# ScalarE takes part of the query spreading, three stacking transfers and half of the masked features; Pool's order and waits change

**Profiler page.** One profiled execution on the slowest core, in us unless ns is written; L12 is line 12 of the kernel. 1 busy time (PEld: TensorE's weight loads), 2 busy tenths in 40 slices (PEclk: granted clock), 3 DMA queues, 4 the chain that ended last, 5 costly groups with the idle time before them and its releaser, 6 DMA issues.

```text
span 584.4 us, 12136 instructions; the slowest of 8 cores (575.2 to 584.4 us)
## 1 busy us (share of the span) xinstructions
PE 495.8 (85%) x4068; PEld 367.6 (63%) x4068; DVE 369.9 (63%) x1276; ACT 311.1 (53%) x892; POOL 244.6 (42%) x475
## 2 busy tenths in 40 slices
PE   2388999678788859999999999789788999998785
PEld 1265667444555647887878888457555868876562
DVE  6399899529746463654636556745757566655776
ACT  1198999713111226565555554535377666774633
POOL 5473511167623270908055100542147564544254
PEclk9999999978978868999999999999999999998999
DMA  7832100030000020412010000000000000000000
GB/s 183 238 79 74 41 16 1 2 101 1 1 1 3 1 54 1 148 63 56 1 46 11 2 1 2 0 1 2 0 1 3 0 2 2 2 2 2 0 11 27
DMA packets 22524, 17.25 MB, mean 30 GB/s; under 512 B 3632, under 2 KB 21184, under 8 KB 21952
## 3 DMA queue, kind: packets, MB, share of 16 engines
q1 hardware_dynamic: 21648, 16.10, 9.7%
q10 hardware_dynamic: 816, 0.39, 0.3%
HBM read 9.67 MB, written 0.52 MB: 17 GB/s over the span
## 4 chain that ended last, share of the span: by engine, by line
PE 64%; DVE 15%; ACT 9%; issue 6%; POOL 3%; DMA 1%; ACTq 1%; DVEq 0%; POOLq 0%
PE banks L1500 8%; PE banks L2234 4%; PE banks L1518 4%; PE banks L2264 4%; PE banks L2217 4%; PE banks L1737 3%; PE banks L1508 3%; PE banks L2243 3%; PE banks L524 3%; PE banks L2276 3%; PE banks L1535 2%; PE banks L2220 2%; PE banks L688 2%; PE banks L537 2%; PE banks L1034 2%
## 5 line engine op out<-in xcount | busy, mean ns | idle before, releaser
L1997 POOL TENSOR_SCALAR r_pt<-r_pt,c_share 128x128 f32<-128x128 f32 (+1 forms) x128 | 52.9, 425 | 83.3 <-DVE c_share L2120 83.2
L1283 ACT ACTIVATE r_prob<-banks,r_nmax 128x256 f32<-128x256 f32 x128 | 51.5, 485 | 51.8 <-DVE r_nmax L1388 51.8
L1388 DVE TENSOR_REDUCE r_nmax<-banks 128x2 f32<-128x512 f32 x64 | 41.2, 685 | 47.3 <-PE banks L1508 44.1
L322 ACT ACTIVATE a_prob<-a_sc,a_nmax 128x256 f32<-128x256 f32 x128 | 55.8, 505 | 17.5 <-DVE a_nmax L406 17.5
L1500 PE MATMUL banks<-r_kt,r_spread 128*128 128x256 f32 x256 | 61.4, 383 | 0.0
L120 POOL TENSOR_SCALAR root<-moments 128x2 f32<-128x2 f32 x32 | 6.1, 191 | 129.6 <-DVE moments L153 117.4
L2031 ACT ACTIVATE r_pt<-r_pt,c_nmax 128x128 f32<-128x128 f32 (+1 forms) x128 | 56.6, 450 | 0.0
L406 DVE CUSTOM_DVE_ANT_0 a_sc<-banks,a_bias 128x256 f32<-128x256 f32 x128 | 48.0, 417 | 12.4 <-PE banks L514 11.9
L1500 PEld LDWEIGHTS banks<-r_kt,r_spread 128*128 128x128 f32 x256 | 46.9, 193 | 5.5
L524 PE MATMUL banks<-ident,a_prob 128*128 128x128 f32 x256 | 39.5, 278 | 7.7 <-ACT a_pt L330 3.1
L2111 DVE CUSTOM_DVE_ANT_0 r_pt<-banks,c_mask 128x128 f32<-128x128 f32 (+1 forms) x128 | 37.1, 353 | 10.6 <-PE banks L2234 10.1
(11 more groups left out here) (261 smaller groups left out, 1174.1 us busy)
## 6 DMA issues: line engine op xcount, KB each, us to landing
a_bias<-in_a_bias SPq DMA_DIRECT2D x4, 1024.0 KB, 9.8
r_stack<-r_parts SPq DMA_DIRECT2D x48, 64.0 KB
a_stack<-a_parts SPq DMA_DIRECT2D x42, 64.0 KB
x_stream<-in_x SPq DMA_DIRECT2D x4, 128.0 KB, 5.4
g_w<-in_g_w SPq DMA_DIRECT2D x1, 512.0 KB, 3.9
c_wq<-in_c_wq SPq DMA_DIRECT2D x1, 512.0 KB, 4.8
c_wk<-in_c_wk SPq DMA_DIRECT2D x1, 512.0 KB, 5.7
c_wv<-in_c_wv SPq DMA_DIRECT2D x1, 512.0 KB, 6.5
```

The source lines that it names most:

```text
L322: ins = act.activation(prob[:, at, qt, :], sc[:, at, qt, :], ACT.Exp, bias=nmax[:, at, qt:qt + 1], scale=-1.0)
L1283: ins = act.activation(prob[:, s % 4, i, :], ps_s[:, s % 4, i * SEQ:(i + 1) * SEQ], ACT.Exp, bias=nmax[:, s % 4, i:i + 1], scale=-1.0)
L1997: ins = pool.tensor_scalar(prob[:, at, span], prob[:, at, span], 0.0, share[:, at, t:t + 1], ALU.add, ALU.mult)
```

**Timings so far.**

- median of 3 runs: 599.51 us (583.96 to 604.14)
- profiled execution, its own time: 586.22 us
- its span, slowest core: 584.4 us
- spans of the 8 cores: 575.2 to 584.4 us
- PE busy: 495.8 us (85%)
- DVE busy: 369.9 us (63%)
- ACT busy: 311.1 us (53%)
- POOL busy: 244.6 us (42%)
- chain that ended last, by engine: PE 64%, DVE 15%, ACT 9%, issue 6%, POOL 3%

**Task.**

```python
def _L0_attn_b_ref(x, ...):                  # stage b, 16 heads of 8
    q = jax.nn.relu(q) + FEATURE_EPS
    k = jax.nn.relu(k) + FEATURE_EPS
    kv = jnp.cumsum(jnp.einsum('bhld,bhle->bhlde', k, v), axis=2)
    k_cum = jnp.cumsum(k, axis=2)
    num = jnp.einsum('bhld,bhlde->bhle', q, kv)
    den = jnp.maximum(jnp.einsum('bhld,bhld->bhl', q, k_cum)[..., None], DEN_EPS)
    out = num / den
...
def _L1_attn_a_ref(x, ...):                  # stage r, 16 heads of 8
    E = rel_emb[rel_idx]
    scores = (jnp.einsum('bnqd,bnkd->bnqk', Q, K) + jnp.einsum('bnqd,qkd->bnqk', Q, E)) * inv_sqrt_d
    attn = jax.nn.softmax(scores, axis=-1)
    out = jnp.einsum('bnqk,bnkd->bnqd', attn, V)
```

**Modification.** In stage r, for batch 0, VectorE spreads heads 0 to 7 and ScalarE heads 8 to 15, and ScalarE issues three of the twelve stacking transfers. In all batches PE waits for the stack behind the first key products and no longer ahead of them. In stage b ScalarE makes two of the four masked query tiles, with a scaled copy of the mask as bias, and Pool makes the other two before the key tile. Pool takes the root for the experts' tile 3 ahead of the features of batch 0 and normalises that tile behind them. The large memsets of Pool are cut into pieces.

```diff
...
     nc = c["nc"]
     sp, pool, act, dve, pe = nc.sync, nc.gpsimd, nc.scalar, nc.vector, nc.tensor
     B, last = c["batches"], c["last"]
-    NS = 4
+    NS, BY_ACT = 4, 2
     KV = DH + 1
     sb = lambda name, shape, dt=F32: ctx.enter_context(nc.sbuf_tensor("b_" + name, shape, dt))
     sem = lambda n: nc.alloc_semaphore("b_" + n)
     wq, wk, wv, wo, bv, bk_row, bo = (sb(n, [P, D]) for n in ("wq", "wk", "wv", "wo", "bv", "bk_row", "bo"))
     bqk, own, causal, mine = sb("bqk", [P, 2]), sb("own", [P, NH * KV]), sb("causal", [P, P]), sb("mine", [P, NS])
+    mine_eps = sb("mine_eps", [P, NS])
     xh, xt = sb("xh", [P, TPB, D]), sb("xt", [P, 2, SEQ])
     raw = sb("raw", [P, 2, SEQ])
     k_all, qz = sb("k_all", [P, 2, SEQ]), sb("qz", [P, 2, NS, SEQ])
...
     ps_qk, ps_xt = c["psum"][:, 7], c["psum"][:, 7, 0:SEQ]
     weights, n_weights = sem("weights"), 16 * 11
-    preset, set_before = c["preset"], c["preset_before"]["b"]
+    preset, set_before, scaled = c["preset"], c["preset_before"]["b"], c["scaled"]
     xh_done, xt_ps, xt_sb, qk_ps, v_ps, raw_done, qk_sb, v_sb, kn_sum, kn_done, kv_ps, kv_sb = (
         sem(n) for n in ("xh_done", "xt_ps", "xt_sb", "qk_ps", "v_ps", "raw_done", "qk_sb", "v_sb", "kn_sum", "kn_done",
                          "kv_ps", "kv_sb"))
...
     def features(n):
         u = n % 2
         pool.wait_ge(weights, n_weights)
-        pool.wait_ge(raw_done, n + 1)
+        pool.wait_ge(raw_done, 2 * n + 1)
         if later(n, 2):
             pool.wait_ge(av_done, NG * (n - 1))
-        pool.tensor_scalar(k_all[:, u, :], raw[:, 1, :], FEATURE_EPS, 1.0, ALU.add, ALU.mult)
-        for m in range(NS):
-            ins = pool.tensor_scalar(qz[:, u, m, :], raw[:, 0, :], FEATURE_EPS, mine[:, m:m + 1], ALU.add, ALU.mult)
-        ins.then_inc(qk_sb, 1)
+        for m in range(BY_ACT, NS):
+            pool.tensor_scalar(qz[:, u, m, :], raw[:, 0, :], FEATURE_EPS, mine[:, m:m + 1], ALU.add, ALU.mult)
+        pool.wait_ge(raw_done, 2 * n + 2)
+        pool.tensor_scalar(k_all[:, u, :], raw[:, 1, :], FEATURE_EPS, 1.0, ALU.add, ALU.mult).then_inc(qk_sb, 1)
     def copy_xt(n):
...
         act.wait_ge(weights, n_weights)
         act.wait_ge(qk_ps, n + 1)
         if later(n):
-            act.wait_ge(qk_sb, n)
-        act.activation(raw[:, 0, :], ps_qk[:, 0:SEQ], ACT.Relu, bias=bqk[:, 0:1])
+            act.wait_ge(qk_sb, 2 * n)
+        act.activation(raw[:, 0, :], ps_qk[:, 0:SEQ], ACT.Relu, bias=bqk[:, 0:1]).then_inc(raw_done, 1)
         act.activation(raw[:, 1, :], ps_qk[:, SEQ:2 * SEQ], ACT.Relu, bias=bqk[:, 1:2]).then_inc(raw_done, 1)
+        act.wait_ge(raw_done, 2 * n + 1)
+        act.wait_ge(scaled, 2)
+        if later(n, 2):
+            act.wait_ge(av_done, NG * (n - 1))
+        for m in range(BY_ACT):
+            ins = act.activation(qz[:, n % 2, m, :], raw[:, 0, :], ACT.Identity, bias=mine_eps[:, m:m + 1], scale=mine[:, m:m + 1])
+        ins.then_inc(qk_sb, 1)
     def copy_out(n, half):
         act.wait_ge(av_done, n * NG + 2 * half + 2)
...
         act.activation(att_t[:, :], ps_at, ACT.Copy).then_inc(at_sb, 1)
     def act_start():
+        act.wait_ge(weights, n_weights)
+        act.mul(mine_eps[:, :], mine[:, :], FEATURE_EPS).then_inc(scaled, 1)
         copy_xt(0)
         relu_qk(0)
         copy_xt(1)
...
     def transpose_x(n):
         pe.wait_ge(xh_done, n + 1)
         if later(n):
-            pe.wait_ge(raw_done, n)
+            pe.wait_ge(raw_done, 2 * n)
         for t in range(TPB):
             ins = pe.transpose(ps_xt[:, t * P:(t + 1) * P], xh[:, t, :], c["ident"][:, :])
         ins.then_inc(xt_ps, 1)
...
         u = n % 2
         if k == 0:
-            pe.wait_ge(qk_sb, n + 1)
+            pe.wait_ge(qk_sb, 2 * n + 2)
             if n == 0:
                 pe.wait_ge(kv_sb, 1)
         if k >= 2 or later(n):
...
             sp.dma_start(dst[:, :], w[src]).then_inc(weights, 16)
         sp.dma_start(table32, w["table"]).then_inc(weights, 16)
+    HIGH = Q_PART.count(0)
+
+    def stack_term(engine, n, t, side):
+        engine.dma_start(stack[term_rows(t, side), n % 2], parts[:, Q_PART[t], side, :]).then_inc(stacked, 16)
+
     def stack_up(n):
         sp.wait_ge(q_sb, n + 1)
         if later(n, 2):
...
             if Q_PART[t]:
                 sp.wait_ge(parts_done, 2 * n + Q_PART[t])
             for side in range(2):
-                sp.dma_start(stack[term_rows(t, side), n % 2], parts[:, Q_PART[t], side, :]).then_inc(stacked, 16)
+                if later(n) or t >= HIGH or side == 0:
+                    stack_term(sp, n, t, side)
+
+    def act_stack_up():
+
+        act.wait_ge(preset, set_before + 5)
+        act.wait_ge(q_sb, 1)
+        for t in range(HIGH):
+            stack_term(act, 0, t, 1)
     def sync_all(others):
         sp.wait_ge(preset, set_before + 5)
...
     def preset_buffers():
         pool.memset(split_q[:, :, :], 0.0).then_inc(preset, 1)
         pool.memset(parts[:, 0], 0.0).then_inc(preset, 1)
-        pool.memset(va[:, :, :, :, :], 0.0).then_inc(preset, 1)
-        pool.memset(stack[:, 0], 0.0).then_inc(preset, 1)
+        for u in range(2):
+            for t in range(TPB):
+                ins = pool.memset(va[:, u, t], 0.0)
+        ins.then_inc(preset, 1)
+        for h in range(0, NH, 4):
+            ins = pool.memset(stack[:, 0, h:h + 4], 0.0)
+        ins.then_inc(preset, 1)
         pool.wait_ge(preset, set_before + 4)
         pool.memset(va[:, :, :, :, DH:DH + 1], 1.0).then_inc(preset, 1)
     def preset_second_stack():
         pool.wait_ge(table_done, 1)
-        pool.memset(stack[:, 1], 0.0).then_inc(preset, 1)
+        for h in range(0, NH, 4):
+            ins = pool.memset(stack[:, 1, h:h + 4], 0.0)
+        ins.then_inc(preset, 1)
     def split(engine, n):
...
         engine.tensor_tensor(lo, rest[:, :, :], mid, ALU.subtract).then_inc(parts_done, 1)
         spread_out(engine, n)
+    BY_DVE = 8
+
     def spread_out(engine, n):
-        engine.tensor_tensor(spread[:, n % 2], qt[:, :].rearrange("p (t q o) -> p q o t", t=TPB, o=1).broadcast_to([P, P, NH, TPB]),
-                             own[:, :].rearrange("p (o h t) -> p o h t", o=1, t=1).broadcast_to([P, P, NH, TPB]),
+        heads = NH if later(n) else BY_DVE
+        engine.tensor_tensor(spread[:, n % 2, :, 0:heads, :],
+                             qt[:, :].rearrange("p (t q o) -> p q o t", t=TPB, o=1).broadcast_to([P, P, heads, TPB]),
+                             own[:, 0:heads].rearrange("p (o h t) -> p o h t", o=1, t=1).broadcast_to([P, P, heads, TPB]),
                              ALU.mult).then_inc(spread_done, 1)
+
+    def act_spread_out():
+
+        act.wait_ge(q_sb, 1)
+        for h in range(BY_DVE, NH):
+            ins = act.activation(spread[:, 0, :, h, :], qt[:, :].rearrange("p (t q) -> p q t", t=TPB), ACT.Copy, scale=own[:, h:h + 1])
+        ins.then_inc(spread_done, 1)
     def scale_bias():
...
         if part == 0:
             act.wait_ge(qk_ps, n + 1)
             if later(n):
-                act.wait_ge(spread_done, n)
+                act.wait_ge(spread_done, n + 1)
                 act.wait_ge(parts_done, 2 * n)
             copy_split(split_q)
         else:
...
     def act_start(ending, side):
         copy_xt(0)
         ending()
-        act.wait_ge(scaled, 2)
+        act.wait_ge(scaled, 3)
         act.wait_ge(preset, set_before + 5)
         copy_q(0, 0)
         copy_q(0, 1)
         copy_k(0)
+        act_stack_up()
         copy_xt(1)
+        act_spread_out()
         side()
         exps(0, 0)
         exps(0, 1)
...
     def scores(n, visit):
         u, h = n % 2, n * STEPS + 2 * visit
         if visit == 0:
-            pe.wait_ge(stacked, STACK * (n + 1))
-            pe.wait_ge(spread_done, n + 1)
+            pe.wait_ge(spread_done, n + 2)
             pe.wait_ge(qk_sb, n + 1)
         if h >= 4:
             pe.wait_ge(e_done, h - 2)
...
                 q0 = (2 * s + i) * UQ
                 pe.matmul(ps_s[:, s % 4, i * SEQ:(i + 1) * SEQ], spread[:, u, q0:q0 + UQ].rearrange("p q h t -> p (q h t)"),
                           kt[:, u, :], start=i == 0, stop=False)
+        if visit == 0:
+            pe.wait_ge(stacked, STACK * (n + 1))
         for s in (2 * visit, 2 * visit + 1):
             for i in range(2):
                 q0 = (2 * s + i) * UQ
...
             for n in range(2):
                 f["up"]["root"](n)
                 b["norm"](n)
+            a["up"]["root"](3, twice=True)
             b["features"](0)
-            f_ready(3, a["up"])
+            f["norm"](3)
             b["features"](1)
             pool.wait_ge(a["up"]["summed"], B)
             r["preset_buffers"]()
...
             def in_b_first(s):
                 if s == 0:
                     pe.wait_ge(b["kv_sb"], 1)
-                    pe.wait_ge(b["raw_done"], 2)
+                    pe.wait_ge(b["raw_done"], 4)
                 if s < f["PHASES"]:
                     f_pair(1, s)
```

(2 more changed lines are left out.)

**Effect.** Faster: a run takes 1.5% less time than it did.

The changed kernel takes 0.9845 of the time before, with a 95% interval of 0.9814 to 0.9876. On some 584 us that is 9.1 us less (7.2 to 10.9), where 3.9 us had been forecast. Its median is 590.61 us (575.35 to 594.96, 5 runs) against 599.51 us (583.87 to 604.14, 5 runs). Both medians lie high because three of the five runs of either kernel had one die at a lower clock; the ratio is taken without these, so from two runs after the change.

What follows compares the result with a forecast made beforehand. PE was taken to bound the rest of the kernel, with Pool on the chain where the change acts. 2.2 + 1.2 + 0.5 = 3.9 us off 586.22 gave about 582 us, range 575 to 597.

Steps and rivals of the forecast that it cites:

- One batch's scores wait 2.2 us for Pool's tiles, half of the tiles gives back 1.2 us: Stage b: scores wait 2.2 us for Pool's masked tiles; moving half the tiles to ScalarE should give back about 1.2 us.
- Spreading by halves gives 2.2 us: Start of stage r: with 8 of 16 heads VectorE needs about half, so Pool and PE go on about 2.2 us earlier.
- The stalls of VectorE beside Pool's memsets go, worth 0.5 us: Stage b: VectorE freed by up to 3 us, but PE and ScalarE have their own chain, so 0.5 us counted.
- Transfers on ScalarE and the later wait for the stack give nothing more: Stage r: no further gain, as the twelve transfers were issued by 216.0, 7 us before the scores.
- The rest of the kernel keeps its length: Outside the places changed in stages b and r: PE bounds the kernel there, and its length does not change.

**Why the direction was right and the size less than half.**

The kernel became 9.1 us faster (ratio 0.9845, interval 0.9814 to 0.9876), and the prediction was 3.9 us. **The main cause is the masked query tiles of stage b: with ScalarE making two of the four, and nothing else changed, the kernel took 0.9894 of the time (0.9864 to 0.9924), 6.2 us less, while the wait that the prediction priced is only 1.0 us shorter. Most of the rest is TensorE's clock**, which spends less time at half speed when PE waits less: over all runs that the ratio uses it averaged 0.9694 with this part alone and 0.9606 before, some 10 us less at half clock.

- *One batch's scores wait 2.2 us for Pool's tiles, half of the tiles gives back 1.2 us.* Right for the wait: from the first ReLU to the scores of batch 2 it is 2.78 us instead of 3.80. But it was not the only wait of PE that Pool's work on the tiles made: in the opening of stage b, PE waited 1.0 to 1.7 us for a normalised tile of the experts on 6 of the 8 cores before, and on no core longer than 0.3 us after the change. The sum had no term for it.
- *Spreading by halves gives 2.2 us.* Right, and so was the mechanism. Pool's 2-column operation beside VectorE's spreading took 4.25 us before and 2.35 us after, as long as VectorE's instruction, and PE's wait for the experts' tile fell from 4.48 to 2.08 us. With this part alone the kernel took 0.9965 of the time (0.9941 to 0.9988), 2.0 us less. The Trainium skill, in "SBUF — State Buffer", section "SBUF: two separate sides", calls the port pair shared by VectorE and Pool "an **exclusive lock**, not a bandwidth split"; a Pool instruction of two columns that lasts as long as the 4.41 us spreading beside it agrees.
- *The stalls of VectorE beside Pool's memsets go, worth 0.5 us.* Right within the measurement. A cast and a key step of 3.10 and 3.09 us became 1.22 and 0.52 us, and with the memsets in pieces alone the kernel took 0.9982 of the time (0.9962 to 1.0002), about 1 us less. This part, in which Pool also takes the experts' root earlier, and the masked tiles open the same place: each alone removed PE's wait for the experts' tile in the opening, and the stretch from the first copy of b_xt to the second of b_ot is 29.1 us before, 28.4 with this part alone, 27.2 with the masked tiles alone and 27.3 with the whole change.
- *Transfers on ScalarE and the later wait for the stack give nothing more.* Nothing else can be told: these alone gave 0.9978 (0.9952 to 1.0004), with the start of stage r up to its first scores 17.9 us long as before.
- *The rest of the kernel keeps its length.* **This is the step that failed.** The sum had durations at the clock that the trace happened to show and no term for a clock that changes with the waits. From the first b_xt copy to the first scores of stage r a core spent on average 34.1 us at half clock (1.2 GHz instead of 2.4) before and 20.2 us after.

What half clock costs is seen where neither order nor waits changed, from the sixth to the seventh copy of b_ot. In all eight profiled kernels, 64 cores, this stretch lasts 11.0 us on cores with none of it at half clock, 12.6 to 12.7 us with 3.4 us of it, and 14.2 us with 6.8 us. That is 0.47 us for each microsecond at half clock. A group of its matmuls on core 1, before and after:

```profile
183.56 3.40 PE L688 MATMUL banks<-f_xt,f_w1s 128*128 128x256 f32 x8
```

```profile
181.33 1.97 PE L688 MATMUL banks<-f_xt,f_w1s 128*128 128x256 f32 x8
```

The middle of the stage, from the second copy of b_ot to the last of b_att_t, fell from 52.2 to 48.1 us, by 4.1 us, and its time at half clock from 11.2 to 4.0 us. In its first part, up to the fourth copy of b_ot, cores with no half clock take 15.2 us where Pool makes all four masked tiles and 14.0 us where it makes two: 1.2 us by the work itself. The other 2.9 us go with the 7.2 us less at half clock, at 0.40 us each. For the whole way to the first scores the parts can only be estimated. Straight lines through length against half-clock time, for the 8 cores before and the 8 after and with one slope in each stretch, give 3.4 us direct (0.8 in the opening of stage b, 1.1 in its middle, 1.5 at the start of stage r) and 5.1 us by the clock (1.0, 3.0 and 1.2), of 8.5 us. The middle is the surest; in the opening the points scatter by about 0.5 us, and at the start of stage r much of the removed wait was itself at half clock, so some of the 1.2 us there is the wait: spreading by halves alone shortened this stretch by 2.4 us.

That the clock follows the wait, and is not chance, rests above all on two kernels: the one with the masked tiles alone, above, and one in which five extra Pool operations made the wait of batch 2 1.8 us longer in the new kernel. This brought falls of the clock back 37 to 43 us behind the first b_xt copy on 5 of 8 cores, after none, lowered the granted clock, averaged over the runs that the ratios use, from 0.9688 to 0.9622, and cost 6.4 us (ratio to before 0.9954 against 0.9845). A third kernel supports it at this place only. Six extra matmuls ahead of the wait for batch 2 in the old kernel, with the tiles ready no earlier, left none of these falls on 8 cores, against 13 on 32 with that wait unfilled, and the kernel took 0.9966 of the time (0.9946 to 0.9985). But its granted clock averaged 0.9611, as before, and its mean core was only 0.3 us shorter: the slowest core gained, and the total time at half clock did not fall. The Trainium skill, in "TensorE: Matmul & The Clock Gate", section "Part 1: The HAM clock gate (the "warmup" mystery)", says that "the default state is throttled, and activity releases the throttle"; the fall of the granted clock to 0.5 behind a PE that was busy for 2.74 of 5 us, and its stay at 1.00 behind 4.19 us on the same core with the wait filled, agree.

What stays open: how much of the longer wait's 6.4 us is chance, since a stretch that it cannot reach also had 2.2 us more at half clock, and the time of the changed kernel rests on two runs; why the filled wait left the total time at half clock as it was; and how the gain divides between the wait of batch 2 and the one in the opening. ScalarE's share and Pool's new order of the tiles were not tried apart.

**What to carry to other kernels.**

Where PE is busy for most of the time but not all, price a removed wait twice: by its length, and by the time at half clock that follows it in the trace. Here 1.8 us more of a wait in front of dense work cost 6.4 us. The rows that tell are the granted clock behind the wait, on all cores and in several runs, not on one: a change can take the falls away at one place and leave the total as it was. If a wait cannot be shortened, it may be worth a try to put work into it that nobody needs: six such matmuls made the slowest core of this kernel about 2 us faster, and the mean core hardly at all.

**What the hardware did that was not expected.**

- With PE idle for no more than 2.0 us in one piece ahead of the scores of batch 2 (1.6 to 2.0 us, with other waits before it), the granted clock fell to 0.5 on 13 of 32 cores; the others had the same idle time and no fall there. The same program gave from 13.7 to 25.2 us at half clock in stage b on the cores of one execution, and stage b lengths of 78.2 to 83.7 us.
- Beside Pool's memset of 128x4096 bf16, 3.51 us long, VectorE's cast of 383 columns lasted 3.10 us and a 128x128 step 3.09 us. With the same memset in four pieces neither lasted more than 1.22 us.
